# A decoder layer on one core: GpSimd's scan inputs released by earlier events, and attention's root and shift placed ahead of its key products

### Which function is being tuned?

```python
# 1. selective scan (512 channels, 16 states)
x_inner, z = split(layernorm(x) @ W_in)
xc    = silu(causal_conv4(x_inner) + conv_b)
draw, Bm, Cm = split(xc @ W_xproj)              # 1, 16, 16
delta = softplus(draw * w_dt + b_dt)
h_t   = exp(delta_t * A) * h_(t-1) + (delta_t * xc_t) * Bm_t
y     = (sum_n h_t[n] * Cm_t[n] + xc * D_param) * silu(z)
x     = x + y @ W_out
# 2. cross attention, 16 heads of 16, 64 keys
q, k, v = layernorm(x) @ Wq.T + bq, ctx @ Wk.T + bk, ctx @ Wv.T + bv
x     = x + softmax(q k^T / 4) v @ Wo.T + bo
# 3. mixture of experts: 64 experts, 8 per token, and a shared one
x     = x + shared(layernorm(x)) + routed(layernorm(x))
```

### What does the change do?

SyncE loads the scan's chunk 0 two turns earlier, and its first two B rows ahead of the last store but one. GpSimd no longer waits for all stores, but for the last projection, convolution and x_proj, and for the stores of xc. The zeroing of c_carry moves from GpSimd to VectorE, and so the counts of c_dbx_ok lose their offset of two. The negation of A moves to the start of VectorE's first stage; its c_diag follows its own last delta. ScalarE no longer waits for c_set. VectorE waits for the delta and B/C stores only behind the fourth scan. In attention VectorE takes root and shift ahead of the values and keys; the keys of batch 0 (`x_keys(0)`) come next, those of the others behind the memsets, and TensorE waits for each batch's keys only at that batch's first score.

```diff
--- before.py
+++ after.py
@@ -489,16 +489,18 @@
                     store(i + 2, st_sz, a_ev_ok, (i + 3) * 8, d_sz, a_sz[:, (i + 2) % 2, :])
                 if in_range(i + 1, CHUNKS):
                     store(i + 1, st_xc, a_xc_ok, (i + 2) * DG, d_xc, a_xc[:, (i + 1) % 2, :])
+                if isinstance(i, int) and i == CHUNKS - 1:
+
+                    sp.wait_ge(a_xc_ok, CHUNKS * DG)
+                    for n in range(2):
+                        wait_from_one(sp, c_bb_ok, n * 16)
+                        load_b(0, n, n)
                 if in_range(i - 1, CHUNKS):
                     store(i - 1, st_delta, a_delta_ok, i, d_delta, a_delta)
-                if isinstance(i, int) and i == CHUNKS - 1:
+                if isinstance(i, int) and i == CHUNKS - 3:
 
                     for view, src in ((c_delta, d_delta), (c_xc, d_xc), (c_sz, d_sz)):
                         sp.dma_start(view[:, 0, :], src[0]).then_inc(c_ld, 16)
-
-            rotation(sp, a_stores, *A_TURNS)
-            all_stored(sp)
-
 
             C_ARRAYS = ((c_delta, d_delta), (c_xc, d_xc), (c_sz, d_sz))
 
@@ -509,6 +511,9 @@
             def load_b(c, n, slot):
                 rows = d_bc[c, n:n + BGRP, :].rearrange("n t -> (n t)").partition_broadcast(P)
                 sp.dma_start(flat(c_bb[:, slot]), rows).then_inc(c_bb_ok, 16)
+
+            rotation(sp, a_stores, *A_TURNS)
+            all_stored(sp)
 
             NB = STATE // BGRP
             sp.wait_ge(a_lp_ok, CHUNKS)
@@ -518,9 +523,10 @@
                 for g in range(NB):
 
 
-                    wait_apart(sp, c_dbx_ok, (c * NB + g + 1) * BGRP, ld_x[0], 2 * 16)
-                    wait_from_one(sp, c_bb_ok, (c * NB + g) * 16)
-                    load_b(c, g * BGRP, g % 2)
+                    if g >= 2 or not first_chunk(c):
+                        wait_apart(sp, c_dbx_ok, (c * NB + g - 1) * BGRP, ld_x[0], 2 * 16)
+                        wait_from_one(sp, c_bb_ok, (c * NB + g) * 16)
+                        load_b(c, g * BGRP, g % 2)
                     if g == 3:
 
                         wait_from_one(sp, c_yg_ok, c * QT)
@@ -588,8 +594,10 @@
         def _(pool):
 
             NB = STATE // BGRP
-            all_stored(pool)
-            nc.gpsimd.memset(c_carry, 0.0).then_inc(c_dbx_ok, 2 * BGRP)
+            pool.wait_ge(a_xz_ok, CHUNKS * 8)
+            pool.wait_ge(a_xc_ok, CHUNKS * DG)
+            pool.wait_ge(a_sp_ok, CHUNKS)
+            pool.wait_ge(st_xc, CHUNKS * 16)
 
             def input_step(c, g):
 
@@ -734,8 +742,6 @@
             rotation(act, a_turn, *A_TURNS)
 
 
-            act.wait_ge(c_set, 1)
-
             def c_scaled(c, n, q):
 
                 act.wait_ge(c_turn_ok, turned(c, n, q))
@@ -1149,7 +1155,7 @@
                 for k in range(KD):
                     ins = mm(psum[:, 2 + b, 0:D], x_ctx[:, k, b, :], x_w[:, WV, k, :], start=(k == 0), stop=(k == KD - 1))
                 ins.then_inc(x_v_ps, 1)
-            pe.wait_ge(x_kv_ok, 1)
+            pe.wait_ge(x_kT_ok, KD)
 
             def x_rows(j):
                 pe.wait_ge(x_xn_ok, j + 1)
@@ -1167,6 +1173,8 @@
                 ins.then_inc(x_q_ok, 1)
 
             def x_score(j):
+                if j % (SEQ // P) == 0:
+                    pe.wait_ge(x_kv_ok, j // (SEQ // P) + 1)
                 pe.wait_ge(x_qT_ok, j + 1)
                 wait_from_one(pe, x_sub_ok, j)
                 for k in range(KD):
@@ -1448,17 +1456,19 @@
                     a_size(i)
 
             a_norm(0)
+            dve.wait_ge(setup, 1)
+            ts(flat(a_neg[:, :, :]), flat(a_neg[:, :, :]), -1.0, None, ALU.mult).then_inc(c_scan_ok, DG)
             rotation(dve, a_turn, *A_TURNS)
 
 
-            all_stored(dve)
-            dve.wait_ge(setup, 1)
-            v.link(ts(flat(a_neg[:, :, :]), flat(a_neg[:, :, :]), -1.0, None, ALU.mult))
+            dve.wait_ge(a_delta_ok, CHUNKS)
+            v.link(nc.vector.memset(c_carry, 0.0))
             for g in range(DG):
                 ins = ts(c_diag[:, g, :], s_ident[:, :], d_par[:, g:g + 1], None, ALU.mult)
-                if g == 0:
-                    ins.then_inc(c_scan_ok, DG)
             ins.then_inc(c_set, 1)
+            dve.wait_ge(a_sp_ok, CHUNKS)
+            dve.wait_ge(st_xc, CHUNKS * 16)
+            dve.wait_ge(st_sz, CHUNKS * 16)
 
             def scan(c, n, g):
 
@@ -1470,7 +1480,7 @@
                     elif not first_chunk(c):
                         dve.wait_ge(c_turn_ok, turned_before(c) - (HSLOTS - 1 - n) * QT)
                     wait_from_one(dve, c_carry_ok, c * STATE + (n - STATE + 1))
-                    dve.wait_ge(c_dbx_ok, c * STATE + (n + 1 + 2 * BGRP))
+                    dve.wait_ge(c_dbx_ok, c * STATE + (n + 1))
                 dve.wait_ge(c_da_ok, c * (STATE * DG) + (n * DG + g + 1))
                 nc.vector.tensor_tensor_scan(c_h[:, n % HSLOTS, g, :], psum[:, DA + g % DA_BANKS, :],
                                              c_dbx[:, n % 2, g * CHUNK:(g + 1) * CHUNK],
@@ -1519,6 +1529,8 @@
                 for slot in range(STATE * DG):
                     n, g = slot // DG, slot % DG
                     scan(c, n, g)
+                    if slot == 3 and first_chunk(c):
+                        all_stored(dve)
                     if slot == 7:
                         keep_skip(c)
                     if not first_chunk(c):
@@ -1557,20 +1569,25 @@
             v.link(nc.vector.memset(x_vb, 0.0))
             nc.vector.memset(x_vb[0:KEYS, :, :, HD], 1.0)
             nc.vector.memset(x_vb[KEYS:P, :, :, 2 * HD + 1], 1.0)
-            dve.wait_ge(x_kT_ok, KD)
+            roots(3)
+            stt(shift[:, :], mean[:, :], -1.0, rstd[:, :], ALU.mult, ALU.mult).then_inc(shift_ok, 1)
+
+            def x_keys(b):
+
+                for k in range(KD):
+                    ins = tt(x_kb[:, b, k], x_kT[:, k, b, :].rearrange("p (o t) -> p o t", o=1).to_broadcast([P, HPT, KEYS]),
+                             x_mask.rearrange("p (h o) -> p h o", o=1).to_broadcast([P, HPT, KEYS]), ALU.mult)
+                ins.then_inc(x_kv_ok, 1)
+
             for b in range(BATCH):
-                for k in range(KD):
-                    tt(x_kb[:, b, k], x_kT[:, k, b, :].rearrange("p (o t) -> p o t", o=1).to_broadcast([P, HPT, KEYS]),
-                       x_mask.rearrange("p (h o) -> p h o", o=1).to_broadcast([P, HPT, KEYS]), ALU.mult)
                 dve.wait_ge(x_v_ps, b + 1)
                 for two in range(2):
                     rows, cols = slice(two * KEYS, (two + 1) * KEYS), slice(two * (HD + 1), two * (HD + 1) + HD)
                     ins = tt(x_vb[rows, b, :, cols],
                              psum[rows, 2 + b, 0:D].rearrange("p (h d) -> p h d", h=PAIRS)[:, :, two * HD:(two + 1) * HD],
                              x_bv[rows, :].rearrange("p (h d) -> p h d", h=PAIRS)[:, :, two * HD:(two + 1) * HD], ALU.add)
-            ins.then_inc(x_kv_ok, 1)
-            roots(3)
-            stt(shift[:, :], mean[:, :], -1.0, rstd[:, :], ALU.mult, ALU.mult).then_inc(shift_ok, 1)
+            dve.wait_ge(x_kT_ok, KD)
+            x_keys(0)
             for b in range(DROWS - 1):
                 nc.vector.memset(d_row[b][:, :, D:ROW], 0.0)
             nc.vector.memset(r_acc[:, 0, :], 0.0)
@@ -1578,6 +1595,8 @@
             nc.vector.memset(r_bound, 0.0)
             nc.vector.memset(r_had[:, 0, :], 0.0)
             v.link(nc.vector.memset(r_old, 1.0))
+            for b in range(1, BATCH):
+                x_keys(b)
 
             scores = psum[:, 2:4, :].rearrange("p a (h t) -> p (a h) t", t=KEYS)
             mixed = psum[:, 6, 0:HEADS * (HD + 1)].rearrange("p (h d) -> p h d", d=HD + 1)
```

### What does the profiler show before the change?

How to read it: one execution, slowest core, us unless ns; L and a number is a source line. 1 busy time by engine, 2 the same in 40 slices (tenths; PEclk the granted TensorE clock), 3 DMA queues, 4 the chain that set the end, 5 groups by cost and what they waited for, 6 DMA issues and landing times.

```text
span 2208.6 us, 39211 instructions
## 1 busy us (share of the span) xinstructions
PE 1861.9 (84%) x9016; PEld 1276.2 (58%) x9016; DVE 1678.8 (76%) x3756; ACT 1189.9 (54%) x2140; POOL 1225.2 (55%) x905
## 2 busy tenths in 40 slices
PE   6994689898988999897998889898999998999600
PEld 2331445565555555565876765555888877888500
DVE  5887899998999999996679974454666665666588
ACT  3577587776777777773667763332333333333200
POOL 0000798787979788781106777764555554555400
PEclk9997799999999999998999989999999999999855
DMA  3335413222131313224992234223776777666487
GB/s 128 137 134 204 131 51 102 77 67 97 49 100 45 99 42 105 95 61 155 340 337 89 100 131 156 101 89 108 221 209 196 206 217 229 185 163 164 172 330 275
DMA packets 176861, 325.63 MB, mean 147 GB/s; under 512 B 22690, under 2 KB 130212, under 8 KB 165668
## 3 DMA queue, kind: packets, MB, share of 16 engines
q1 hardware_dynamic: 97476, 168.14, 23.8%
q10 hardware_dynamic: 51552, 78.65, 12.5%
q0 software_dynamic: 27648, 76.58, 9.3%
HBM read 173.61 MB, written 149.69 MB: 146 GB/s over the span
## 4 chain that ended last, share of the span: by engine, by line
PE 58%; DVE 19%; issue 9%; ACT 6%; DMA 5%; ACTq 1%; POOL 1%; DVEq 1%; POOLq 0%; SPq 0%
PE psum L1319 12%; DVE arena L1475 8%; PE psum L1330 6%; PE psum L1071 6%; PE psum L1038 5%; PE psum L1255 5%; PE psum L1310 3%; DMA arena<-d_outs 3%; PE psum L979 3%; PE psum L1268 3%; DVE arena L1492 2%; PE psum L982 2%; ACT arena L744 2%; PE psum L1087 2%; ACT psum L771 2%
## 5 line engine op out<-in xcount | busy, mean ns | idle before, releaser
L1475 DVE TENSOR_TENSOR_SCAN arena<-psum,arena 128x512 f32<-128x512 f32 x512 | 621.8, 1265 | 36.1 <-ACT psum L771 28.7
L616 POOL TENSOR_TENSOR arena<-arena 128x2048 f32<-128x2048 f32 x128 | 580.4, 4535 | 0.1
L654 POOL DMA_INDIRECT d_outs<-arena x320 | 307.6, 961 | 254.8 <-DVE arena L1817 145.1
L771 ACT ACTIVATE psum<-arena,a_neg 128x512 f32 (+1 forms) x512 | 350.4, 689 | 128.9 <-DVE arena L1475 125.3
L1038 PEld LDWEIGHTS psum<-s_ident,arena 128*128 128x128 f32 x2048 | 243.0, 145 | 301.5 <-ACT arena L744 115.2
L1071 PE MATMUL psum<-arena,s_ident 128*128 128x512 f32 x768 | 405.1, 610 | 0.0
L1038 PE MATMUL psum<-s_ident,arena 128*128 128x128 f32 x2048 | 313.2, 284 | 70.6 <-ACT arena L744 53.5
L1319 PE MATMUL psum<-arena 128*128 x1280 | 334.0, 384 | 12.5 <-issue 5.9
L647 POOL DMA_INDIRECT d_rows<-arena,s_ct x256 | 248.6, 971 | 91.3 <-issue 75.7
L744 ACT ACTIVATE arena<-psum,s_ct 128x512 f32<-128x512 f32 x384 | 259.0, 675 | 46.4 <-PE psum L1038 34.2
L1809 DVE TENSOR_TENSOR arena<-arena,psum 128x128 f32<-128x128 f32 x320 | 91.9, 287 | 198.3 <-ACT arena L915 198.3
(11 more groups left out here) (208 smaller groups left out, 2785.2 us busy)
## 6 DMA issues: line engine op xcount, KB each, us to landing
d_rows<-arena SPq DMA_DIRECT2D x40, 1056.0 KB, 12.3
arena<-d_rows ACTq DMA_DIRECT2D x320, 132.0 KB
arena<-d_bc SPq DMA_DIRECT2D x128, 256.0 KB, 3.3
arena<-d_outs ACTq DMA_DIRECT2D x32, 1024.0 KB, 7.1
arena<-in_experts SPq DMA_DIRECT2D x128, 192.0 KB
arena<-d_delta SPq DMA_DIRECT2D x9, 1024.0 KB, 4.9
arena<-d_xc SPq DMA_DIRECT2D x9, 1024.0 KB, 8.1
arena<-d_sz SPq DMA_DIRECT2D x9, 1024.0 KB, 6.9
```

The costliest lines, as they stand in the source:

```text
L616: nc.gpsimd.tensor_tensor(c_dbx[:, n % 2, :].rearrange("p (g t) -> p g t", g=DG), c_u[:, c % 2, :].rearrange("p (g t) -> p g t", g=DG), b, ...
L654: pool.indirect_dma_start(d_outs, bass.IndirectOffsetOnAxis(ap=e_idx[b], axis=0), e_o[b], None).then_inc(e_st[b], 16)
L771: nc.scalar.activation(psum[:, DA + g % DA_BANKS, :], c_delta[:, c % 2, g * CHUNK:(g + 1) * CHUNK], ACT.Exp, scale=a_neg[:, g, n:n + 1]).t ...
L1475: nc.vector.tensor_tensor_scan(c_h[:, n % HSLOTS, g, :], psum[:, DA + g % DA_BANKS, :], c_dbx[:, n % 2, g * CHUNK:(g + 1) * CHUNK], c_carr ...
```

### What were the times without the change?

| what | value |
|---|---|
| time, median of 3 | 2205.42 us (2204.11 to 2210.18) |
| the profiled execution | 2210.45 us, its span 2208.6 us |
| busy share of the span | PE 84%, DVE 76%, POOL 55%, ACT 54% |
| 0 to 226 us (projection) | PE 165.6 busy, DVE 164.4, ACT 134.4, POOL 0.2 |
| 226 to 1024 us (scans) | PE 714.2, DVE 742.7, ACT 584.5, POOL 643.4 |
| 1024 to 1037 us (to attention) | PE 5.5, DVE 11.8, ACT 3.2, POOL 1.3 |
| 1037 to 1525 us (attention, routing, shared expert) | PE 440.9, DVE 312.6, ACT 261.2, POOL 272.7 |
| 1525 us to the end (experts, gathering) | PE 535.7, DVE 447.4, ACT 206.6, POOL 307.6 |

### What was expected?

The prediction took two hand-overs, projection to scan and scan to attention, to be bound by chains of waits, not engine throughput. Gains of 11.5 + 2.8 = 14.3 us take 2205.4 to 2191 us, range 2185 to 2198.

### Did it help?

New time over old: 0.9947, so faster.

| | before | after |
|---|---|---|
| median | 2209.25 us (7 runs, 2204.11 to 2212.97) | 2198.11 us (7 runs, 2193.80 to 2202.48) |
| ratio, 95% interval | | 0.9947 (0.9932 to 0.9963), that is 11.7 us less (8.2 to 15.0) |
| profiled execution, its span | 2210.45, 2208.6 us | 2202.48, 2200.5 us |
| busy: PE, DVE, POOL, ACT | 84%, 76%, 55%, 54% | 85%, 76%, 56%, 54% |
| first scan | 237.44 us | 225.87 us |

The starts are of one profile each; the profiled execution is the slowest of the changed kernel's seven. How far single profiles wander is seen in two runs further down whose code up to attention is that of the kernel before: their first scan started at 235.65 and 235.63 us, 1.8 us earlier than 237.44, for no change.

The account below looks back on a forecast made before the run.

Parts of the forecast that it names:

- The scans: Projection to scan: first scan waits only for VectorE, about 225 us, gaining 12.4 us, 11.5 net, arriving whole.
- 0.9 had been taken off: Third state's product in the scans: its B row is requested after the last store has landed, costing 0.9 us.
- The overlap: Before the first scan: GpSimd's inputs and two products (about 14 us) end near 219, ahead of VectorE's 223.6.
- this slowing: Before the first scan: GpSimd's products slow VectorE beside them; with delayed stores, gain eaten, about 2207 us.
- Attention's start: Scan to attention: first tile's normalising, transposing and query run under key and value products; first score some 7.4 us earlier.
- The cap: Attention: GpSimd cannot scatter before zeroing DMAs land at 1167.0, then scatters almost without pause; most of the lead is lost.
- The size of the cap: Attention loop: first scatter moves only from 1170.5 to 1167.7 us, so the loop keeps about 2.8 us.
- The danger: Projection: three 1 MB loads delay stores by 9 us each, VectorE's last additions wait; first gain eaten, about 2207 us.

### Why the forecast of about 14 us less came out at about 12

The main cause of the outcome is the scan half, the earlier start of the scans: GpSimd began its inputs at 203.6 us in place of 227.6, because it waits for the stores of xc and no longer for all stores, and with this half alone the kernel took 0.9945 of the time before (12.1 us less, 9.1 to 15.2). The whole change took 0.9947 (11.7 us less, 8.2 to 15.0). The attention half alone (root and shift first, keys batch by batch) took 0.9998 (0.4 us less, 2.9 less to 2.0 more). The forecast was 14.3 us less than 2205.42 (the median of the first three runs), that is 2191; 11.7 us less than that median would be 2193.7. The medians of all runs are 2209.25 and 2198.11. The 14.3 lie within the interval of the measured time, so the missing 2.6 us are not shown to be more than noise; of the two terms of the sum, 11.5 us for the scans and 2.8 for attention, the second is the likelier to be too large.

- **The scans: first scan at about 225, 12.4 us earlier, 11.5 net.** Right in its mechanism, and a little large in the profile. The first scan started at 225.87 us in place of 237.44, which is 11.6 us, and profiles without any edit there differ by up to 1.8 us in this start. The third state's scan came 10.1 us earlier (237.33 for 247.45), since its B row is only asked for after the last store has landed: its product waited 11.06 us for that row and the scan 1.38 us for the product. So 1.5 us were lost between the two, where 0.9 had been taken off. At the end of the scans 9.4 us of the lead were left in that profile, and chunk by chunk it stood between 9.4 and 10.9. The timed 12.1 us of this half contain the 11.5, and the 10 of the profile as well.
- **The overlap: inputs and two products end near 219, ahead of VectorE's last addition.** The order held and the size was missed: they ended at 221.6, and VectorE's last addition, which had been taken to end at 223.6 as before, ended at 224.8. GpSimd and VectorE held each other up: two products took 12.95 us together, 8.96 before, and VectorE's scalar_tensor_tensor of L1433 took 3.40 us in place of 2.29. That 1.1 and 0.2 us on the addition ahead of it lie on the path to the first scan. The forecast had named this slowing as a risk and put it at nothing in its sum.
- **Attention's start: first score 7.4 us earlier.** Right: the first tile is normalised 5.60 us after the end of the scans, 13.05 before.
- **The cap: the zeroing of d_rows gates the first scatter, and the scatters pace the loop.** Right in kind. With half of the zeroing moved into the scans, the attention half did bring time: 6.8 us less (3.5 to 10.2), where it brought 0.4 with all of the zeroing behind the scans, and the moved zeroing alone brought nothing (ratio 1.0010, 0.9998 to 1.0023). About 2 of the 6.8 us went with a higher granted clock of TensorE (an estimate from the runs), and whether that came of the edit is open. Added to the whole change, the moved zeroing gave 2189.74 us, 16.8 us less than before. That a wait for the ring costs time is seen over two tiles (20 to 22) at the full clock: they took 18.6 us before, 21.3 with the attention half alone, beside a wait of 2.44 us, and 18.7 with half of the zeroing moved.
- **The size of the cap: the loop keeps about 2.8 us.** This is the weakest term. The 2.8 was the move of the first scatter to the landing of the zeroing; it moved by 1.9 us against the end of the scans in the changed kernel (147.5 to 145.6 us) and by 2.1 with the attention half alone, since the zeroing itself landed 0.5 to 0.8 us later against that end and the scatter began 0.2 us after the instruction ahead of it. Then the loop, which had come further ahead, ran into the ring of three row buffers: in the changed kernel ScalarE and VectorE waited for the first tile's eight scatters at 1171 us, again at 1228 and at 1314, 10.8 us in sum on VectorE where it had been 4.1. The forecast had put these added waits at nothing. Part of the loss is another thing that it did not have: after the first of these waits TensorE was granted the lower of its two clocks for 6.8 us, which the kernel before was not at that place. How much the loop keeps stays open. Timed, the attention half alone brought 0.4 us, and its interval just reaches 2.8; added to the scan half it brought nothing that can be told from noise (11.7 and 12.1 us less). In the profiles 2.7 us were left at the last shared addition with the attention half alone and 0.5 in the changed kernel, but 0.5 also with the scan half alone.
- **The danger: three earlier 1 MB loads delay the stores, 2207 us.** It did not happen in that size. VectorE's softplus addition of chunk 5 (of 0 to 7) started at 193.61 us (194.35 before). One store of B and C rows was issued at 188.64 in place of 185.51 us, behind the three loads on SyncE's queue, and ScalarE's next copy of such rows was released by its landing; about 0.6 us of an early lead of 0.7 went there.

VectorE and GpSimd meet in one more place, this time to the good. The four small diagonal multiplications on VectorE took 1.20 to 1.30 us each before, beside GpSimd's inputs, and 0.28 us each after, with GpSimd waiting. The Trainium skill ("SBUF — State Buffer", section "Who interferes with whom") says that a VectorE instruction in a two-port mode contends with GpSimd, that one with two inputs in SBUF contends with a GpSimd instruction that reads SBUF, and that whichever issues first holds the shared ports for its whole instruction while the other is blocked. By that rule, the trace agrees: the 3.40 us of L1433 are its usual 2.29 and 1.1 of waiting, started at 213.80 us and so beside a GpSimd product that ended at 215.05, and the PSUM-fed tensor_scalars between the two VectorE instructions took 2.97 us together, 2.96 before.

### What carries over to other kernels?

A lead that is won in front of a stage is worth what the next fixed event lets through: look in the trace for a transfer that starts at the same place in both kernels (here 43 MB of zeroing) and lands after the consumer would now arrive, and count the slack that it had before. When the consumer behind it is nearly always busy and feeds a small ring of buffers, part of the lead is handed back in waits for that ring (here 2.6 us within two tiles). Compare stages over windows with the same granted clock: the scan half alone lost 5.0 us over the same two tiles at 0.78 of full clock, without any such wait. Waits that hold back too much at once (for all stores of all chunks) are worth splitting by what each buffer truly covers: with the scan half alone, which does this, moves the small preparations of VectorE and loads chunk 0 earlier, the first scan came 11.0 us earlier.

### What did the runs show of the hardware?

- Writes in rows of 544 bytes ran at about 283 GB/s and those of 1056 bytes at about 341. Moving 48% of the bytes out of the zeroing therefore shortened it less than in proportion: its traffic ended some 86 us after the first issue (1013.98 us to the slice of 1098 to 1102), that of the whole zeroing 138.8 us after it (1028.22 to 1166.97).

```profile
GB/s 0 51 274 272 343 342 341 341 341 340 341 337 341 341 337 340 341 341 340 337 338 341 340 341 337 340 341 340 339 333 335 335 335 330 329 314 261 20 18 117
```

```profile
GB/s 0 52 274 285 284 283 283 283 283 283 282 282 284 283 281 283 283 283 284 262 276 279 275 269 51 0 0 0 4 0 2 0 0 4 0 0 0 72 105 109
```

The first line is the changed kernel, 1010 to 1165 us in 40 slices, the second the same with half of the zeroing moved, 1005 to 1160 us; both are of the view of the DMA queues.

- 21 MB more written during the scans did not slow them: in the kernel before with half of the zeroing moved into the scans, the DMA share was 0.34 in place of 0.25, and the scans ended at 1022.97 us (1023.02 without).
- The end of the scans, seen from the first scan, varied by 6 us among the seven profiles (782.8 to 788.7 us), with no order by edit. From 897.2 to 995.7 us of the changed kernel, in its last chunk, TensorE was granted 0.95 of its full clock, where the kernel before had 0.98 in the same work (908.2 to 1005.0 us); the lead fell by 1.6 us there.
- Two kernels with nearly the same wait at the same place (TensorE idle for 3.25 us in the changed kernel, 2.98 with the attention half alone) came out differently: the first was granted the lower clock for 6.8 us behind it, the second kept the full clock. Among the 23 and the 17 timed runs of the kernel before, 0.001 of granted clock, averaged over the run, went with 1.4 us.
